# Where the last batch's expert rows are added, and when the accumulating transfers are issued

## What was changed

The units at whose end GpSimd issues the six accumulating transfers become 183 to 188; they were 185, 186, 186, 188, 191 and 191. TensorE's eight products that add the last batch's expert rows now stand behind the last averages and the transposition of the absolute sums, instead of between the averages of the last two units. The products without use that follow (`keep_busy`) are two instead of eight.

```diff
-    ADD_AT = [ALL - 7, ALL - 6, ALL - 6, ALL - 4, ALL - 1, ALL - 1]
+    ADD_AT = [ALL - 9, ALL - 8, ALL - 7, ALL - 6, ALL - 5, ALL - 4]
...
                     average(y, 1, True)
                     average(y, 0, True)
                     average(y, 1, False).then_inc(used, 1)
-                if n == ALL:
-                    experts_of_last()
 
             pe.wait_ge(m_row, B * TB)
             pe.transpose(bank[0][:, 0, 0:P], mrow[:, 0, :, :].rearrange("p h n -> p (h n)"), ident[:, :]).then_inc(ms_t, 1)
+            experts_of_last()
...
-            keep_busy(8)
+            keep_busy(2)
             pe.wait_ge(sums_in, 16 * (2 * NE + 2 + 4))
             keep_busy(2)
```

## The computation

```python
xn = layernorm(x)
# attention
q, k, v = heads(xn @ W_attn + b_attn)
s = q @ k.T
s = s - s.mean(-1)
mad = abs(s).mean(-1) + 1e-6
s = where(causal, s / mad * score_gain, -1000)
r = maximum(s, 0) ** 4
y = (r / (r.sum(-1) + 1e-6)) @ v
attn = y @ W_proj + b_proj
# experts: 2 of 8 for each row
out = x + attn + sum(prob[e] * expert_e(xn) for the two chosen e)
```

## The kernel as it stood

| what | before |
|---|---|
| time, median of 3 runs | 774.3 us (772.63 to 775.49) |
| profiled execution, its own time | 773.55 us |
| its span | 771.7 us |
| TensorE busy | 708.1 us (92%) |
| VectorE busy | 672.6 us (87%) |
| ScalarE busy | 632.4 us (82%) |
| GpSimd busy | 586.0 us (76%) |
| accumulating transfers, GpSimd queue | 6 of 512 KB, median 6.5 us to landing |

### Its profile

How to read it: one execution, slowest core, us unless ns; L and a number is a source line. 1 busy time by engine, 2 the same in 40 slices (tenths; PEclk the granted TensorE clock), 3 DMA queues, 4 the chain that set the end, 5 groups by cost and what they waited for, 6 DMA issues and landing times.

```text
span 771.7 us, 23559 instructions
## 1 busy us (share of the span) xinstructions
PE 708.1 (92%) x8661; PEld 310.8 (40%) x8661; DVE 672.6 (87%) x1962; ACT 632.4 (82%) x1374; POOL 586.0 (76%) x594
## 2 busy tenths in 40 slices
PE   7988888788999999999999989999999999998885
PEld 6632221223444344444445334443434444442225
DVE  7668998989889898999888998889989898899982
ACT  3777998989888887888888978889888888788970
POOL 4004887876989889697878988788978979789880
PEclk8996998999999999999999999999999999999998
DMA  9876123166335433232534434052254623321388
GB/s 259 286 214 231 39 61 72 51 168 176 75 85 176 131 107 87 83 130 54 157 103 121 139 97 128 22 159 102 48 120 134 162 82 111 110 58 28 82 110 172
DMA packets 58371, 91.22 MB, mean 118 GB/s; under 512 B 8960, under 2 KB 41344, under 8 KB 58256
## 3 DMA queue, kind: packets, MB, share of 16 engines
q1 hardware_dynamic: 43200, 75.21, 34.6%
q0 software_dynamic: 10784, 12.53, 7.2%
q10 hardware_dynamic: 4272, 1.98, 0.9%
HBM read 61.29 MB, written 28.06 MB: 116 GB/s over the span
## 4 chain that ended last, share of the span: by engine, by line
PE 49%; POOL 17%; ACT 13%; DVE 12%; issue 7%; DMA 2%; DVEq 0%; ACTq 0%; SPq 0%; POOLq 0%
PE bank L996 19%; PE bank L1007 13%; POOL W L693 8%; DVE W L1349 8%; ACT U L848 6%; PE bank L1079 5%; PE bank L1088 4%; POOL W L682 3%; POOL sorted_x L632 3%; PE bank L920 3%; ACT W L869 2%; DVE junk_V L1341 2%; POOL weighted_y L657 2%; ACT junk_A L840 2%; PE bank L1034 1%
## 5 line engine op out<-in xcount | busy, mean ns | idle before, releaser
L1349 DVE SCALAR_TENSOR_TENSOR W<-bank,U 128x512 f32<-128x512 f32 (+1 forms) x512 | 300.7, 650 | 22.8 <-ACT U L848 20.4
L693 POOL TENSOR_TENSOR W<-W 128x1024 f32<-128x1024 f32 (+3 forms) x216 | 303.8, 1420 | 18.2 <-DVE W L1349 7.8
L996 PE MATMUL bank<-W,VS 128*10 128x512 f32 (+3 forms) x1536 | 292.6, 500 | 20.6 <-POOL W L693 9.9
L996 PE MATMUL bank<-U,usel 128*10 128x512 f32 (+3 forms) x1536 | 287.9, 499 | 0.0
L848 ACT ACTIVATE U<-bank 128x512 f32<-128x512 f32 (+1 forms) x512 | 251.6, 594 | 26.4 <-PE bank L1088 26.3
L1341 DVE TENSOR_SCALAR_CACHE_REDUCE junk_V<-bank 128x128 bf16<-128x128 f32 (+3 forms) x493 | 220.5, 493 | 36.6 <-PE bank L1079 34.2
L869 ACT ACTIVATE W<-W 128x1024 f32<-128x1024 f32 (+3 forms) x168 | 148.9, 911 | 9.3 <-POOL W L682 8.1
L1088 PE MATMUL bank<-QS,KS 48*128 48x512 bf16 (+3 forms) x768 | 134.5, 330 | 10.7 <-DVE W L1349 8.8
L682 POOL TENSOR_SCALAR_AFFINE_SELECT W<-W 128x512 f32<-128x512 f32 x127 | 81.6, 643 | 68.4 <-DVE W L1349 41.7
L840 ACT ACTIVATE junk_A<-bank 128x512 bf16<-128x512 f32 (+2 forms) x147 | 82.4, 564 | 43.5 <-PE bank L1079 40.8
L996 PEld LDWEIGHTS bank<-U,usel 128*10 128x10 f32 x1536 | 67.2, 92 | 84.4 <-issue 78.0
(11 more groups left out here) (166 smaller groups left out, 648.2 us busy)
## 6 DMA issues: line engine op xcount, KB each, us to landing
wb<-in_experts SPq DMA_DIRECT2D x39, 707.0 KB, 5.7
qk_parts<-parts SPq DMA_DIRECT2D x8, 768.0 KB, 6.0
KS<-qk_parts SPq DMA_DIRECT2D x192, 32.0 KB
QS<-qk_parts SPq DMA_DIRECT2D x192, 32.0 KB
xt_all<-sorted_x SPq DMA_DIRECT2D x39, 130.0 KB, 5.9
sorted_x<-xt_all SPq DMA_DIRECT2D x3, 1300.0 KB, 12.5
xn_row<-weighted_y POOLq DMA_DIRECT2D x6, 512.0 KB, 6.5
v_stationary<-vb SPq DMA_DIRECT2D x4, 640.0 KB, 4.9
```

The source lines that it names most:

```text
L693: pool.tensor_tensor(some, some, some, ALU.mult).then_inc(r_ready[n % NU], 1)
L996: last = pe.matmul(acc[32 * g:32 * g + VW, lo:HALF], usel[:, :] if of_u else VS[q % 2][:, j, :, g], (U if of_u else W)[n % NU][:, g, 0:HAL ...
L1349: vec.scalar_tensor_tensor(W[n % NU][:, g, 0:w], score(n, k), 0.0, U[n % NU][:, g, 0:w], ALU.max, ALU.mult).then_inc(w_done, 1)
```

## Measured

Run time stayed within half a per cent, down by 0.45%.

| what | before | after |
|---|---|---|
| time, median of 10 runs | 773.64 us (771.69 to 775.49) | 769.66 us (768.46 to 771.84) |
| ratio, after to before | | 0.9955, 95% interval 0.9943 to 0.9967 |
| profiled execution: time, span | 773.55 us, 771.7 us | 771.84 us, 770.0 us |

The medians lie 4.0 us apart; by the ratio the kernel became faster by 0.45%, some 3.5 us. The profiled execution of the changed kernel is the slowest of its ten, and its clock fell once at 717 to 724 us, ahead of all that the change touches and in no other trace of this study; lengths are therefore taken from a near mark, and the experiments serve as second looks.

A forecast was written before the change was run, and what follows sets the result against it. GpSimd's queue, then a serial chain, bounds the last 45 us. Gains of 1.3, 2 to 3 and about 1 us add to nearly 5, limited by output to 3 to 4: 774.3 - 3.7 = 770.6 us, range 767.3 to 774.0.

The forecast's parts named there:

- first reading: Over the last 45 us, GpSimd's queue sets the pace up to the last averages; behind them runs one serial chain.
- the products of 3.63 us leave the chain and fall into the wait for the sums: Eight expert products of 3.63 us leave the chain ahead of the last averages and fall where TensorE idles awaiting sums.
- GpSimd's two additional issues delay the last square by about 2 us, so the averages end 1.3 us earlier: Two transfers' 3.18 us issue moves ahead of unit 189's mask; 0.99 us idle absorbs some; net, averages end 1.3 us earlier.
- the load of the sums gives back 2 to 3 us: Transfers issued at 750.12 no longer share DMA engines with the sums' 5.35 us load: 2 to 3 us back.
- TensorE no longer idles before the scales, which gives 1 us: TensorE matmuls of 760 to 766, at mean clock 0.54, should run about 1 us faster without idling before the scales.
- the last stores queue behind the earlier batches' output, which limits the gain: 1.5 MB of earlier output leaves behind y loads, at 761.14; last stores queue behind it, gain about 3 to 4 us.

## Afterwards

### Why the prediction was right, and where a step of it failed

The prediction was 770.6 us, a gain of 3.7 us; 769.66 us was measured, 4.0 us below the median before (3.5 us by the ratio). The sum came out, but the step on the last averages failed, and that the number fits so well is in part luck: the 1.3 us that this step should have given did not come, the load of the sums gave more than forecast, and the last stores lost more than forecast.

Main cause of the measured outcome: behind the last averages the work got shorter, by 1.8 us in the changed kernel's own trace (16.4 us instead of 18.2) and by 2.7 us in three other runs that also issue no transfer behind the last square (15.5 to 15.6 us), since the loads of the sums and of y no longer share the DMA engines with two late transfers and TensorE is at full clock there; and the averages themselves did not become later, because the 3.4 us that the expert products took ahead of them pay for the 3.2 us that the earlier transfers cost there. Either part alone does less. With the products moved alone the kernel took 771.29 us (ratio 0.9973): the averages ended 3.4 us earlier, but the y loads then took 5.55 us beside the late transfers, and the rest grew by 1.7 us. With the transfers moved alone it took 772.68 us (0.9989, not clearly different): the rest shrank by 2.7 us and the averages came 3.2 us later. The two ratios add up to 0.38%, the change gives 0.45% with an interval of 0.33 to 0.57%; so the times don't show more than a sum of the parts. The traces show what each part alone leaves in the way: the y loads beside the late transfers in the one, the later averages in the other.

The traces place about 2.5 us of the gain: 4.8 us less on the way from the last averages to VectorE's last instruction, at least 2.1 us more from there to the end, and averages that end 0.2 us later, counted from unit 182's square, a mark just ahead of the change. The rest is not placed: the profiled execution of the kernel before reached that mark 1.3 us later than that of the changed one, though both kernels do the same up to there.

The prediction's first reading, that GpSimd's queue sets the pace of the last 45 us up to the last averages, holds only for the last part of them. In the kernel before the chain of waits stands on VectorE from 725 us on, busy 5.00 of every 5 us up to 740, and on GpSimd from 740.07:

```profile
738.71 1.29 DVE W L1349 x2
...
740.07 0.64 POOL W L682
```

- Step "the products of 3.63 us leave the chain and fall into the wait for the sums": held. Moved alone they shortened the way to the last averages by 3.4 us; they now run from 753.65 to 757.32 us, and the scale steps start at 756.79 us, when the sums land, without a wait for TensorE.
- Step "GpSimd's two additional issues delay the last square by about 2 us, so the averages end 1.3 us earlier": failed, in size and in mechanism. The delay is 3.2 to 3.6 us, so the averages end about where they did (30.1 us behind unit 182's square in a run that differs only behind the averages, 29.9 us before). Leaving out the last two transfers changed nothing clear (769.91 us): GpSimd then waited 2.54 us for VectorE instead. The cost arises at the first transfer. Its issue ahead of unit 184's squares lets TensorE start that unit's averages 1.57 us later, and in all four kernels whose transfers start at unit 183 the granted clock is 0.50 to 0.67 at 730 to 735 us (1.00 in all three whose transfers start at unit 185): the sixteen averages of unit 184 take 3.54 us instead of 1.84. Together these are 3.27 us, the whole delay where the transfers were moved alone. That the wait brings the clock down is not shown: in the changed kernel's own trace the clock fell ahead of the wait. Starting the transfers at unit 185 and still issuing all six ahead of unit 189 is no way out: the clock held at 730, but then two issues stood between the squares of units 188 and 189, TensorE waited 3.97 us for the second of them, its clock fell at 747 us, and the kernel took 771.64 us.
- Step "the load of the sums gives back 2 to 3 us": held, and was somewhat more. It took 5.35 us beside the late transfers and 1.87 us without them, 3.5 us less; 1.88 us with the transfers moved alone. The Trainium skill, in the page "DMA: Bandwidth & Descriptors", section "Issuing engines are not separate DMA queues", says that transfers that ScalarE, SyncE or GpSimd start run on the same DMA engines and interleave. The trace agrees, for the y loads too (5.55 us for the last one beside the late transfers).
- Step "TensorE no longer idles before the scales, which gives 1 us": the gain held, its reason only in part. TensorE was idle for 4.65 us ahead of the sums and its clock was 0.54 at 760 to 766 us; now it is 1.00, and the broadcast of the scales takes 2.05 us instead of 3.07. With the transfers moved alone, and the products still ahead of the averages, it also took 2.05 us at a clock of 1.00, so the early sums suffice for it. The page "TensorE: Matmul & The Clock Gate" of the Trainium skill, section "What's actually happening", has two clock states, of 1.2 and 2.4 GHz, the lower one entered after idleness. The trace agrees on the levels, as the same product takes 0.59 us at the one and 1.06 us at the other; on idleness it agrees at 755 to 760 us, but at 730 us in the changed kernel the lower level came though TensorE had been idle for no more than 0.36 us at a time since 725 us.
- Step "the last stores queue behind the earlier batches' output, which limits the gain": held, and cost more than forecast. The last two stores land 5.2 us after their issue instead of 2.3 (4.4 us in three other runs that issue no transfer behind the last square), and of the 4.8 us that the way to VectorE's last instruction gained, 2.1 to 3.0 us are lost behind it. That the wait for y ahead of that output is what limits the gain is not borne out, though: without this wait the kernel took 769.29 us, no clear difference, since the last y load then took 5.19 us beside the output.

What stays open: what brings the clock down at 730 us; how much of the 1.70 us could be kept by other work on TensorE, which was not tried; and the part of the gain that the traces don't place.

### What to carry to other kernels

Before a transfer's issue is moved forward on an engine that also feeds TensorE, look at which unit's work stands next in that engine's queue: an issue of 1.5 us ahead of work that TensorE will wait for costs itself, and here the clock fell at the same place. Moves that free a chain are best priced in pairs: taking work out of the chain (the products) gave 0.27% of 0.45% while the loads behind it still met other traffic, and clearing the traffic (the transfers) gave nothing clear while it delayed what stood ahead. And a late start of the first transfer is no cure when the others then crowd: with two issues between the squares of two units, TensorE waited 3.97 us for the second.

### What the runs showed of the hardware

- With the first transfer issued behind unit 183 the granted clock was 0.50 to 0.67 at 730 to 735 us in four of four kernels, with the first one behind unit 185 it was 1.00 in three of three. With the early transfers moved alone, TensorE's averages started 1.57 us later and the lower level cost as much again (1.70 us); what brings the clock down there is not shown.
- Taking two issues of some 1.5 us each from GpSimd, which was busy 4.33 to 5.00 of every 5 us from 735 to 750 us, changed nothing clear (769.91 us, against 769.66 us with them): GpSimd then waited 2.54 us for VectorE.
- Two stores of 256 KB land in 2.3 us when they are issued 6.8 us behind the issue of 1.5 MB of other stores, and in 5.2 us when they are issued 3.5 us behind it; the last of four loads of 32 KB took 5.55 us beside transfers of 512 KB.
